# Cross-attention and feed-forward on one core: column-tiled projections behind the values, a third maximum in a score slot, fp32 queries, and a VectorE sum of three tiles

## The chip, the cores and the metric

The kernel runs on one core of one Trainium2 chip. The metric is device time in microseconds, the median of several executions. TensorE (PE in the profile) does the matmuls, VectorE (DVE), ScalarE (ACT) and GpSimd (POOL) the rest of the arithmetic, and SyncE (SP) issues all DMAs.

## The reference

```python
x = x + xattn(layernorm(x), ctx, ...)          # x [1, 2048, 256], ctx [1, 1601, 192]
#   q = LN(x, g) @ Wq ; k, v = split(ctx @ Wkv) ; 16 heads of 64 ; a null key and value in front
#   attn = softmax(q k^T / 8) (2048 x 1602) ; out = LN((attn @ v) @ Wout, g_out)
x = x + ffn(layernorm(x))                      # 3 layers with weights +1/-1: 512->1024->1024->256, relu
```

## The kernel before

The work has three stages. A **head** (to 97 us) transposes the context and x, projects all values to a scratch tensor in HBM and makes keys, queries and row maxima for the first pair of heads. Then come eight **pairs** of heads, 0 to 7. A tail does the output projection, both layer norms and the feed-forward layers.

A pair has four query blocks of 512 (qb 0 to 3) times 13 key tiles of 128, so 52 steps (STEPS), two in each of 26 cycles (CYCLES). In a step TensorE makes the scores of one key tile against one query block for both heads in a slot ps_s[s % 2] (`scores`, 4 products: hi x hi, lo x hi, hi x lo, and the shift by the row maximum). ScalarE takes the exponential into one of 8 ring slots of `prob`. One cycle later `values` multiplies it with the values, the two heads as two column tiles of the array, into ps_o[qb % 2]. GpSimd sums the 13 `prob` tiles of a block (`add`, 12 adds, counted by `sums_made`); a ring slot is written again only when values and sum have read it.

Besides, TensorE needs the row maximum of the scores ahead of time: 64 maxima jobs a pair (`maxima`, 2 heads x 402 keys each, into ps_x), read by VectorE's reduce_max at L990. SA_THREE lists the 12 cycles that have three such jobs instead of two; they stand before, between and behind the two score steps ("pre", "mid", "post"). All wait for `x_free`, VectorE's count of maxima read, since ps_x is one buffer.

Spare jobs use the idle one of the two ps_o banks: keys ("K", 4 a pair) and queries ("Q", 4) of the next pair, the transposition of the maxima ("MX", 4) and the sums of a block over partitions ("L", 4). K_AT, Q_AT, MX_AT and L_AT give their cycles. K, Q and MX are in list "F" and stand ahead of the values; L stands behind them. After a K or Q job ScalarE rounds the result to fp32r (kh, qh), and VectorE makes the remainder (kl, ql) and frees the bank. Keys are one fp32 product over 128 + 66 rows; queries are three fp32r products of split weights and split x (wq_hi, wq_lo, x_hi, x_lo), two halves each.

Every engine runs its instructions in program order, written out by these plans; nothing reorders them. VectorE's order within a cycle is: maxima, remainders of F jobs, reciprocal of a block's sums (RECIP_AT). In the last pair it also turns the ffn weights w0 and w2 (cycle 10) and does the first output block's layer norm (cycles 21 and 24, y0), whose roots GpSimd takes behind its adds i = 1 and 5 of block 3. All DMA issues stand in one order on SP's queue.

Of the kernel before, what the change touches and what calls it, by code (L numbers as in the profile page):

```python
# [21 lines left out]
P = 128  # L22
# [26 lines left out]
YC, SUMS = 4, KT - 1  # L49
# [11 lines left out]
SPLIT_WQ_AT = 4  # L61
SA_THREE = {2, 3, 5, 6, 8, 9, 11, 12, 15, 16, 19, 22}
# [4 lines left out]
def plan_pair(first, last):  # L67

    plan = [{"pre": [], "mid": [], "post": [], "F": [], "L": []} for _ in range(CYCLES)]
# [4 lines left out]
    for c in range(CYCLES):  # L74
        for where in ("pre", "mid", "post") if c in SA_THREE else ("pre", "post"):
            if x < len(stream):
                plan[c][where].append((x, stream[x]))
                x += 1
    y = 0
    for c in range(CYCLES):  # L80
# [3 lines left out]
        for qb in range(QB):  # L84
            if MX_AT[qb] == c and not (last and qb == 0):
                jobs.append(("MX", 1 if qb == 0 else 0, qb))
        for job in jobs:
            plan[c]["F"].append((y, job))
            y += 1
        if last and c in C_AT:  # L90
            plan[c]["F"].append((x, ("C", 0, C_AT.index(c))))
            x += 1
        for qb in range(QB):
            if L_AT[qb] == c and not (first and qb == QB - 1):
                plan[c]["L"].append((y, ("L", -1 if qb == QB - 1 else 0, qb)))
                y += 1
# [9 lines left out]
def plan_head():  # L106
# [42 lines left out]
def y_before(plan, step):  # L149

    c = step // 2 + 1
    jobs = [job for i in range(c) for job in plan[i]["F"] + plan[i]["L"]] + plan[c]["F"]
    return sum(job[0] != "C" for _, job in jobs)


def freed_by(s):

    return SUMS * (s // KT) + max(s % KT, 1)
# [24 lines left out]
def xattn_ffn_kernel(nc, x, ctx_in, mask, g_norm, null_kv, wq, wkv, wout, g_out, k0, k1, k2, s0, s1, s2, out):  # L183
# [5 lines left out]
    with ExitStack() as es:  # L189
# [31 lines left out]
        mx = sb("mx", [P, 2, 8])  # L221
# [6 lines left out]
        wq_hi, wq_lo = sb("wq_hi", [P, DC, P], F32R), sb("wq_lo", [P, DC, P], F32R)  # L228
# [15 lines left out]
        x_hi = sb("x_hi", [P, DC, SEQ], F32R)  # L244
        x_lo = sb("x_lo", [P, DC, SEQ], F32R)
# [12 lines left out]
        acc = [sb(f"acc{r}", [P, 2, QW]) for r in range(2)]  # L258
        end_all = at[""]
# [25 lines left out]
        otb = sb("otb", [P, PAIRS, QW], region="tail0")  # L285
# [64 lines left out]
        wq_rounded, wq_split, x_rounded = sem("wq_rounded"), sem("wq_split"), sem("x_rounded")  # L350
# [5 lines left out]
        sums_made = sem("sums_made")  # L356
# [31 lines left out]
        def x_count(j, pair):  # L388
# [3 lines left out]
            return X_PAIR * pair[0] + HEAD_X + j  # L392

# [50 lines left out]
        def _(sp):  # L444
# [164 lines left out]
        def _(gp):  # L609
# [27 lines left out]
            gp.wait_ge(init, 8)  # L637
# [3 lines left out]
            def add(n, u, qb, kt):  # L641
# [861 lines left out]
```

## Time and profile before

| | |
|---|---|
| median of 3 runs | 1498.97 us (1498.4 to 1501.85) |
| profiled execution | 1499.41 us, span 1497.6 us |
| PE busy | 1409.3 us, 94% |
| DVE busy | 727.2 us, 49% |
| ACT busy | 636.4 us, 42% |
| POOL busy | 994.7 us, 66% |
| granted TensorE clock, mean | 0.990 |

Busy time is the sum of an engine's instructions, so a nearly full TensorE still can hold short waits and changes of array shape, which the view in order of time shows. Line numbers L... are those of the kernel before.

### The profile page before, as it was taken

Reading aid. Unit: us, or ns where it says so; the run is one execution under the profiler, and the core shown is the slowest. Engines: PE = TensorE matmul, PEld = TensorE weight load, DVE = VectorE, ACT = ScalarE, POOL = GpSimd, SP = SyncE. Lnnn points to the kernel's source line nnn. Section 1 sums busy time; section 2 is a strip of 40 time slices with the busy share of each in tenths; the row PEclk is TensorE's granted clock in tenths of the full one; section 3 lists DMA queues with packets and bytes.
Section 4 is the critical chain, followed back from the end, with each engine's and each line's share of the span. In section 5 each row is a group of like instructions: output and inputs, shape, how many; then the busy total and the mean of one; then the engine's idle time right before and its main releaser. Section 6 shows DMA issues by size and latency. Waiting matters only on the chain.

```text
span 1497.6 us, 23014 instructions
## 1 busy us (share of the span) xinstructions
PE 1409.3 (94%) x7748; PEld 780.9 (52%) x7748; DVE 727.2 (49%) x988; ACT 636.4 (42%) x768; POOL 994.7 (66%) x505
## 2 busy tenths in 40 slices
PE   6989999999999999999999999999988996999998
PEld 3334454445445444554454445444543553877877
DVE  6534544554545455445544455445445346444542
ACT  4234444444444444454444444444443443232232
POOL 2027789788977987898789778978897757101100
PEclk9999999999999999999999999999999998999999
DMA  5240001000100110001001000100040220101000
GB/s 144 77 129 1 16 15 45 16 15 16 50 10 15 30 39 16 15 23 44 15 16 47 16 16 15 45 16 15 16 152 15 72 71 22 65 14 56 14 14 14
DMA packets 55020, 54.01 MB, mean 36 GB/s; under 512 B 13745, under 2 KB 41332, under 8 KB 54900
## 3 DMA queue, kind: packets, MB, share of 16 engines
q1 hardware_dynamic: 54900, 52.50, 11.1%
q8 instruction: 64, 1.05, 0.3%
q14 instruction: 56, 0.46, 0.1%
HBM read 34.79 MB, written 17.56 MB: 35 GB/s over the span
## 4 chain that ended last, share of the span: by engine, by line
PE 76%; DVE 15%; issue 3%; POOL 2%; DMA 1%; ACT 1%; SPq 1%; DVEq 0%; ACTq 0%; POOLq 0%
PE ps_o L1360 24%; PE ps_s L1347 13%; DVE mxh L990 13%; PE ps_x L1233 12%; PE ps_x L1446 7%; PE ps_s L1446 4%; PE ps_o L1286 3%; PE ps_s L1408 3%; PE ps_o L1274 2%; POOL acc L649 2%; PE ps_o L1301 2%; PE ps_o L1275 1%; PE ps_s L1216 1%; PE ps_s L1218 1%; DVE y L1055 1%
## 5 line engine op out<-in xcount | busy, mean ns | idle before, releaser
L649 POOL TENSOR_TENSOR acc<-acc,prob 128x1024 f32<-128x1024 f32 x352 | 838.0, 2381 | 135.4 <-ACT prob L833 109.8
L990 DVE TENSOR_REDUCE mxh<-ps_x 128x2 f32<-128x804 f32 x512 | 510.3, 997 | 498.5 <-PE ps_x L1233 498.1
L833 ACT ACTIVATE prob<-ps_s,keybias 128x1024 f32<-128x1024 f32 x416 | 451.5, 1113 | 476.1 <-PE ps_s L1347 469.6
L1360 PE MATMUL ps_o<-prob,vp 128*64 128x512 f32 x1664 | 404.0, 606 | 1.6 <-DMA vp<-v_scratch 1.6
L1233 PE MATMUL ps_x<-kh,qh 64*128 64x402 f32 x1024 | 220.7, 427 | 49.1 <-DVE mxh L990 43.6
L1233 PEld LDWEIGHTS ps_x<-kh,qh 64*128 64x128 f32 x1024 | 96.7, 185 | 313.6 <-DVE mxh L990 198.4
L1360 PEld LDWEIGHTS ps_o<-prob,vp 128*64 128x64 f32 x1664 | 101.3, 136 | 187.3 <-issue 166.4
L649 POOL TENSOR_TENSOR acc<-prob 128x1024 f32<-128x1024 f32 x32 | 76.3, 2384 | 137.1 <-ACT prob L833 136.7
L1347 PE MATMUL ps_s<-shift,one_sel 64*128 64x512 f32 x832 | 166.9, 395 | 0.0
L1347 PE MATMUL ps_s<-ql,kh 64*128 64x512 f32 x832 | 166.4, 394 | 0.0
L1347 PE MATMUL ps_s<-qh,kh 64*128 64x512 f32 x832 | 165.6, 393 | 0.0
L1347 PE MATMUL ps_s<-qh,kl 64*128 64x512 f32 x832 | 165.6, 392 | 0.0
L703 POOL TENSOR_TENSOR cve<-cmv,epscol 128x1 f32<-128x1 f32 x24 | 5.2, 215 | 140.2 <-DVE cmv L1118 114.2
L1347 PEld LDWEIGHTS ps_s<-shift,one_sel 64*128 64x128 f32 x832 | 79.7, 186 | 17.5
L1347 PEld LDWEIGHTS ps_s<-ql,kh 64*128 64x128 f32 x832 | 79.3, 185 | 17.1
L1347 PEld LDWEIGHTS ps_s<-qh,kh 64*128 64x128 f32 x832 | 79.6, 186 | 12.2 <-ACT prob L833 4.9
L1347 PEld LDWEIGHTS ps_s<-qh,kl 64*128 64x128 f32 x832 | 79.0, 185 | 4.8
L1446 PE MATMUL ps_x<-h0hi,w 128*128 128x512 f32 x160 | 64.3, 402 | 0.0
L1446 PE MATMUL ps_x<-h0lo,w 128*128 128x512 f32 x160 | 62.4, 390 | 0.0
L758 ACT ACTIVATE s_sb<-ps_o 128x512 f32<-128x512 f32 x31 | 18.6, 600 | 68.8 <-PE ps_o L1301 68.8
L885 ACT ACTIVATE hf<-ps_x,scol 128x512 f32<-128x512 f32 x44 | 30.1, 685 | 32.7 <-PE ps_x L1446 30.4
L1408 PE MATMUL ps_s<-wo_sb,otb 128*128 128x256 f32 x192 | 43.4, 379 | 0.0
(152 smaller groups left out, 1180.2 us busy)
## 6 DMA issues: line engine op xcount, KB each, us to landing
rb<-r_scratch SPq DMA_DIRECT2D x64, 128.0 KB, 2.9
o_scratch<-o_sb SPq DMA_DIRECT2D x32, 256.0 KB, 2.1
otb<-o_scratch SPq DMA_DIRECT2D x4, 2048.0 KB, 8.0
v_scratch<-vsb SPq DMA_DIRECT2D x13, 512.0 KB, 3.2
vp<-v_scratch SPq DMA_DIRECT2D x8, 832.0 KB, 4.7
xs<-in_x SPq DMA_DIRECT2D x4, 512.0 KB, 6.7
xres<-in_x SPq DMA_DIRECT2D x1, 2048.0 KB, 12.7
out<-obuf SPq DMA_DIRECT2D x8, 256.0 KB, 2.1
```

The lines of the kernel that those rows point to most:

```text
L649: gp.tensor_tensor(a, so_far, prob[:, slot(u, s), :, :], ALU.add).then_inc(sums_made, 1)
L833: act.activation(prob[:, slot(u, s), :, :], ps_s[s % S_BUFS][:, :, :], ACT.Exp, bias=keybias[:, kt:kt + 1], scale=SCALE).then_inc(p_made, 1)
L885: act.activation(hf[j % 2][:, :], ps_f[j % 3], ACT.Relu, scale=scale).then_inc(h_made, 1)
L990: dve.reduce_max(mxh[:, :, qt, quarter], ps_x[:, :, 0:MXW], AX.X).then_inc(x_free, 1)
L1233: last = pe.matmul(ps_x[:, g, 0:MXW], qh[u][rows(g), (4 * qb + qt) * P:(4 * qb + qt + 1) * P], kh[u][rows(g), quarter * MXW:(quarter + 1) ...
L1274: pe.matmul(ps[:, 0:KCH], wkp0[nu][:, :], cT0[:, cols], start=True, stop=False)
L1286: last = pe.matmul(ps[:, :], w[:, half, :], part[:, half, cols], start=(k == 0), stop=(k == len(terms) - 1))
L1301: last = pe.matmul(ps[rows(g), :], ones[:, :], acc[qb % 2][:, g, :], start=True, stop=True)
L1347: last = pe.matmul(ps_s[s % S_BUFS][:, g, :], left[rows(g), cols], right[rows(g), qs], start=(left is kh[u] and right is qh[u]), stop=(lef ...
L1360: last = pe.matmul(ps_o[qb % 2][rows(g), :], vp[u][:, kt, rows(g)], prob[:, slot(u, s), g, :], start=(kt == 0), stop=(kt == KT - 1))
L1408: last = pe.matmul(ps_c[t % 2][:, 0:DIM], otb[:, k, t * P:(t + 1) * P], wo_sb[:, k, :], start=(k == 0), stop=(k == PAIRS - 1))
L1446: last = pe.matmul(ps_f[j % 3], weights[:, k, m * P:(m + 1) * P], part[:, k, :], start=(k == 0 and part is hi), stop=(k == depth - 1 and p ...
```

## The change

Five things change together.

1. The third maxima job of a cycle goes into score slot ps_s[0], behind both score steps and the second maximum ("bank" in place of "mid"). It waits for the exponential of the first step (`p_made`), and the next cycle's first scores wait for VectorE's reading of it. The list of cycles with three is new: 7, 13, 20, 21 in place of 5, 11, 16, 19. In the head the jobs alternate between ps_x and ps_s[0].
2. K, Q and MX jobs now stand behind the values, with L, in list "spare". They are written as two column tiles of 64, as the values are.
3. Queries are one fp32 product of unsplit weights and x (2 halves x 2 column tiles). The roundings and splits of the weights (ScalarE, GpSimd) and x_lo (VectorE, head) go. In the head all four query jobs stand ahead of the maxima.
4. MX is a matmul of mx, padded to 64 columns, with the identity.
5. Of each block's 13 tiles, VectorE sums three neighbours (`add_three`, one instruction a head, 2 a block) into acc_d, and GpSimd adds 10 times instead of 12, acc_d last. The first of the three is tile 4 or, where the ring would wrap, 5 or 6 (`d_first`). The two instructions stand at the end of VectorE's work of two neighbouring cycles: 4 and 5, 10 and 11, 18 and 19 in even pairs (17 and 18 in odd), 23 and 24 in even pairs (24 and 25 in odd).

otb moves to another place in SBUF, and the transposed x is one fp32 tensor xT.

```diff
-SA_THREE = {2, 3, 5, 6, 8, 9, 11, 12, 15, 16, 19, 22}
+SA_THREE = {2, 3, 6, 7, 8, 9, 12, 13, 15, 20, 21, 22}
...
+def d_first(u, qb):
+
+    kt = 4
+    while (STEPS * u + KT * qb + kt) % RING > RING - 3:
+        kt += 1
+    return kt
+
+
+def sums_of(u, qb):
+
+    d = d_first(u, qb)
+    order = [kt for kt in range(KT) if not d <= kt < d + 3]
+    return order + ["D"]
...
+            def add_three(n, u, qb, g, first):
+
+                b = blocks(n, qb)
+                s = KT * qb + d_first(u, qb)
+                dve.wait_ge(p_made, S_BUFS + STEPS * n + s + 3)
+                if not (first and qb == 0):
+                    before = sums_of(u, qb - 1) if qb else sums_of(1 - u, QB - 1)
+                    dve.wait_ge(sums_p, 1 + SUMS_P * (b - 1) + before.index("D"))
+                dve.reduce_sum(acc_d[:, g, :], prob[:, slot(u, s):slot(u, s) + 3, g, :].rearrange("p r q -> p q r"),
+                               AX.X).then_inc(sums_d, 1)
...
                     for qb in range(QB):
                         if RECIP_AT[qb] == c and not (first and qb == 3):
                             invert(n - 1 if qb == 3 else n, qb, first and qb == 0)
+                        for g in range(2):
+                            if c == (KT * qb + d_first(u, qb) + 2) // 2 + 1 + g:
+                                add_three(n, u, qb, g, first)
...
-                    pe.matmul(ps[:, 0:KCH], wkp0[nu][:, :], cT0[:, cols], start=True, stop=False)
-                    pe.matmul(ps[:, 0:KCH], wkp1[nu][:, :], cT1[:, cols], start=False, stop=True).then_inc(y_job_made, 1)
+                    for g in range(2):
+                        pe.matmul(ps[rows(g), 0:KCH], wkp0[nu][:, rows(g)], cT0[:, cols], start=True, stop=False)
+                    for g in range(2):
+                        last = pe.matmul(ps[rows(g), 0:KCH], wkp1[nu][:, rows(g)], cT1[:, cols], start=False, stop=True)
+                    last.then_inc(y_job_made, 1)
...
-                    terms = [(w, k, part) for w, part in ((wq_hi, x_hi), (wq_hi, x_lo), (wq_lo, x_hi)) for k in range(DC)]
-                    for k, (w, half, part) in enumerate(terms):
-                        last = pe.matmul(ps[:, :], w[:, half, :], part[:, half, cols], start=(k == 0), stop=(k == len(terms) - 1))
+                    for k in range(DC):
+                        for g in range(2):
+                            last = pe.matmul(ps[rows(g), :], wqp[:, k, rows(g)], xT[:, k, cols], start=(k == 0), stop=(k == DC - 1))
...
                 for c in range(CYCLES):
+                    taken = plan[c - 1]["bank"] if c else []
                     for j, job in plan[c]["pre"]:
-                        maxima(j, job, pair)
+                        pe.wait_ge(x_free, x_count(j, pair) - len(taken))
+                        maxima(j, job, pair, ps_x)
+                    for j, job in taken:
+                        pe.wait_ge(x_free, x_count(j, pair) + 1)
                     scores(n, u, 2 * c)
-                    for j, job in plan[c]["mid"]:
-                        maxima(j, job, pair)
                     scores(n, u, 2 * c + 1)
                     for j, job in plan[c]["post"]:
-                        maxima(j, job, pair)
-                    for j, job in plan[c]["F"]:
-                        if job[0] == "C":
-                            attn_out_0(job[2], j)
-                        else:
-                            spare(c, j, job, pair)
+                        pe.wait_ge(x_free, x_count(j, pair))
+                        maxima(j, job, pair, ps_x)
+                    for j, job in plan[c]["bank"]:
+                        pe.wait_ge(p_made, S_BUFS + STEPS * n + 2 * c + 1)
+                        maxima(j, job, pair, ps_s[0])
+                    for j, i in plan[c]["C"]:
+                        attn_out_0(i, j)
...
-                    for j, job in plan[c]["L"]:
+                    for j, job in plan[c]["spare"]:
                         spare(c, j, job, pair)
```

Besides, in every engine's program the old lists "F" and "L" are now one list "spare", read behind the values.

TensorE, cycle 3 of the first pair, from the second maximum to the next cycle's first. Before (L1233 maxima, L1347 scores, L1274 and L1275 keys, L1360 values; x2 stands for the two heads):

```order
L1233 MATMUL ps_x<-kh_79,qh_77 128x402 x2
L1347 MATMUL ps_s<-qh_77,kh_79 128x512 x2
L1347 MATMUL ps_s<-qh_77,kl_80 128x512 x2
L1347 MATMUL ps_s<-ql_78,kh_79 128x512 x2
L1347 MATMUL ps_s<-shift_81,one_sel 128x512 x2
L1233 MATMUL ps_x<-kh_79,qh_77 128x402 x2
L1274 MATMUL ps_o<-cT_84,wkp_1_74 128x416
L1275 MATMUL ps_o<-cT_85,wkp_1_76 128x416
L1360 MATMUL ps_o<-prob,vp_93 64x512 x4
L1233 MATMUL ps_x<-kh_79,qh_77 128x402 x2
```

Now, from the second step's scores on (L1242 maxima, L1362 scores, L1375 values, L1284 and L1286 keys):

```order
L1362 MATMUL ps_s<-qh_75,kh_77 128x512 x2
L1362 MATMUL ps_s<-qh_75,kl_78 128x512 x2
L1362 MATMUL ps_s<-ql_76,kh_77 128x512 x2
L1362 MATMUL ps_s<-shift_79,one_sel 128x512 x2
L1242 MATMUL ps_x<-kh_77,qh_75 128x402 x2
L1242 MATMUL ps_s<-kh_77,qh_75 128x402 x2
L1375 MATMUL ps_o<-prob,vp_90 64x512 x4
L1284 MATMUL ps_o<-cT_81,wkp_1_72 64x416 x2
L1286 MATMUL ps_o<-cT_82,wkp_1_74 64x416 x2
L1242 MATMUL ps_x<-kh_77,qh_75 128x402 x2
```

The maximum ahead of the second step's scores has gone behind the one in ps_x and into ps_s, and the keys have gone behind the values and are 64 columns wide.

VectorE, cycles 4 to 6 of the first pair. Before (L968 is the remainder of the keys, jobs of cycles 3, 5 and 6; L990 maxima):

```order
L968 TENSOR_TENSOR kl_90<-ps_o,kh_89 128x416
L990 TENSOR_REDUCE mxh<-ps_x 128x2 x5
L968 TENSOR_TENSOR kl_90<-ps_o,kh_89 128x416
L990 TENSOR_REDUCE mxh<-ps_x 128x2 x3
L968 TENSOR_TENSOR kl_90<-ps_o,kh_89 128x416
```

Now (L975 remainder, L997 maxima, L1027 the sum of three tiles):

```order
L975 TENSOR_TENSOR kl_87<-ps_o,kh_86 128x416
L997 TENSOR_REDUCE mxh<-ps_x 128x2 x2
L1027 TENSOR_REDUCE acc_d<-prob 128x512
L997 TENSOR_REDUCE mxh<-ps_x 128x2 x2
L975 TENSOR_TENSOR kl_87<-ps_o,kh_86 128x416
L1027 TENSOR_REDUCE acc_d<-prob 128x512
L997 TENSOR_REDUCE mxh<-ps_x 128x2 x2
L997 TENSOR_REDUCE mxh<-ps_s 128x2
L975 TENSOR_TENSOR kl_87<-ps_o,kh_86 128x416
```

In cycle 5 the second sum stands between the remainder of that cycle's keys and the first maximum of cycle 6.

## Rows read from the trace of the kernel before

**Rows 1.** The page: busy time of TensorE; the chain that ended last, by engine.

```profile
PE 1409.3 (94%) x7748; PEld 780.9 (52%) x7748; DVE 727.2 (49%) x988; ACT 636.4 (42%) x768; POOL 994.7 (66%) x505
...
PE 76%; DVE 15%; issue 3%; POOL 2%; DMA 1%; ACT 1%; SPq 1%; DVEq 0%; ACTq 0%; POOLq 0%
```

**Rows 2.** The waits, whole span: us in total, times, longest.

```profile
PEld ps_x L1233 <- DVE mxh L990: 198.4, 275, 6.0
...
ACT prob L833 <- POOL acc L649: 6.4, 11, 0.7
```

**Rows 3.** In order of time: a cycle of three maxima with queries. Start, us, engine, line.

```profile
442.75 0.45 PE L1233 MATMUL ps_x<-kh,qh 64*128 64x402 f32 x2
...
444.29 0.45 PE L1233 MATMUL ps_x<-kh,qh 64*128 64x402 f32 x2 [0.17 <-DVE mxh L990]
...
445.83 0.45 PE L1233 MATMUL ps_x<-kh,qh 64*128 64x402 f32 x2 [0.16 <-DVE mxh L990]
...
446.21 0.73 PE L1286 MATMUL ps_o<-x_hi,wq_hi 128*128 128x512 f32 x2
...
447.80 1.94 PE L1360 MATMUL ps_o<-prob,vp 128*64 128x512 f32 x8
...
448.54 0.69 DVE L978 TENSOR_TENSOR ql<-ps_o,qh 128x512 fp32r<-128x512 f32 x1 [1.22 <-ACT qh L740]
...
449.67 0.45 PE L1233 MATMUL ps_x<-kh,qh 64*128 64x402 f32 x2
```

**Rows 4.** The chain in order of time: keys; a cycle of two; one with sums.

```profile
428.67 0.90 PE ps_o L1274 x2
429.57 0.70 PE ps_o L1275 x2
...
460.93 0.38 PE ps_x L1233 x2
...
465.21 0.40 PE ps_x L1233 x2
...
470.55 0.86 PE ps_o L1301 x4
```

**Rows 5.** In order of time: a cycle of two, first maximum and both exponentials.

```profile
319.69 0.45 PE L1233 MATMUL ps_x<-kh,qh 64*128 64x402 f32 x2
...
321.20 2.12 ACT L833 ACTIVATE prob<-ps_s,keybias 128x1024 f32<-128x1024 f32 x2 [0.79 <-PE ps_s L1347]
```

**Rows 6.** In order of time: the cycle behind a sums job.

```profile
395.56 0.45 PE L1233 MATMUL ps_x<-kh,qh 64*128 64x402 f32 x2
395.76 0.60 ACT L758 ACTIVATE s_sb<-ps_o 128x512 f32<-128x512 f32 x1 [2.24 <-PE ps_o L1301]
```

**Rows 7.** The tile mxh on VectorE: duration in ns, min/median/max.

```profile
L990 DVE TENSOR_REDUCE mxh<-ps_x x512: 957/997/1000, 40.5 to 1185.9; 128x2 f32<-128x804 f32 x171
L993 DVE TENSOR_REDUCE mx<-mxh x32: 185/185/186, 77.3 to 1187.0; 128x8 f32<-128x32 f32 x32
```

**Rows 8.** In order of time: the last pair and its end.

```profile
1120.52 0.20 DVE L1001 RECIPROCAL r<-s 128x8 f32<-128x8 f32 x1 [4.76 <-DMA s<-s_scratch]
...
1221.76 10.01 DVE L1055 TENSOR_SCALAR y<-y,y0mv,y0rs 128x256 f32<-128x256 f32 x4 [10.28 <-POOL y0rs L678]
...
1237.84 17.28 POOL L649 TENSOR_TENSOR acc<-acc,prob 128x1024 f32<-128x1024 f32 x7
...
1255.20 0.42 DVE L1146 TENSOR_TENSOR ylo<-ps_o,yhi 128x256 fp32r<-128x256 f32 x1 [7.40 <-POOL acc L649]
```

**Rows 9.** In order of time: the head, a query job and two maxima.

```profile
29.42 0.83 ACT L806 ACTIVATE x_hi<-ps_s,gcol 128x256 fp32r<-128x256 f32 x2
...
31.26 0.70 PE L1286 MATMUL ps_o<-x_hi,wq_hi 128*128 128x512 f32 x2 [1.08 <-issue]
...
82.16 0.45 PE L1233 MATMUL ps_x<-kh,qh 64*128 64x402 f32 x2
...
83.77 0.45 PE L1233 MATMUL ps_x<-kh,qh 64*128 64x402 f32 x2
```

More of the change, by code:

```diff
@@ L48 @@
 S_BUFS = 2
[L49 removed]
+YC, SUMS_P, SUMS_D = 4, 10, 2
 assert STEPS % 2 == 0 and (STEPS - RING // 2) % RING == 0
@@ L74, in plan_pair @@
     for c in range(CYCLES):
-        for where in ("pre", "mid", "post") if c in SA_THREE else ("pre", "post"):
+        for where in ("pre", "post", "bank") if c in SA_THREE else ("pre", "post"):
             if x < len(stream):
@@ L86, in plan_pair @@
                 jobs.append(("MX", 1 if qb == 0 else 0, qb))
+            if L_AT[qb] == c and not (first and qb == QB - 1):
+                jobs.append(("L", -1 if qb == QB - 1 else 0, qb))
         for job in jobs:
-            plan[c]["F"].append((y, job))
+            assert c not in (0, 7, 13, 20)
+            plan[c]["spare"].append((y, job))
             y += 1
         if last and c in C_AT:
-            plan[c]["F"].append((x, ("C", 0, C_AT.index(c))))
+            assert x >= len(stream)
+            plan[c]["C"].append((x, C_AT.index(c)))
             x += 1
[L93 to L96, printed above, removed]
     return plan, x, y
@@ L113, in queries @@
         return [("XT", 2 * c), next(values), ("XT", 2 * c + 1), next(values), ("Q", c), next(values)]
-    order += queries(0) + queries(1)
+    for c in range(4):
+        order += queries(c)
     for j in range(16):
         order += [("SA", 0, j), next(values)]
-        if j in (5, 11):
-            order += queries(2 if j == 5 else 3)
     for j in range(HEAD_SA):
@@ L143, in spare_bank, with freed_by @@
     ended = sum(c > (KT * (qb + 1) - 1) // 2 + 1 for qb in range(QB - 1))
-    if c == 0:
-        return 0, -1
     return 1 - ended % 2, ended
 def y_before(plan, step):
[L151 to L158, printed above, removed]
+    return sum(len(plan[i]["spare"]) for i in range(step // 2 + 1))
+def d_first(u, qb):
[7 more added lines that the diff above has]
+    return order + ["D"]
+def freed_by(u, s):
+    qb, kt = s // KT, s % KT
+    order = sums_of(u, qb)
+    if kt not in order:
+        return "D", SUMS_D * (qb + 1)
+    return "P", SUMS_P * qb + max(order.index(kt), 1)
 def plan_chain():
@@ L392, in x_count, with head_x @@
             return X_PAIR * pair[0] + HEAD_X + j
+        def head_x(j):
+            return ps_s[0] if j % 2 else ps_x
         def y_count(j, pair):
@@ L678, in body @@
                             gp.tensor_tensor(y0rs[r][:, :], y0var[r][:, :], minus_half[:, :], ALU.pow).then_inc(y0_root, 1)
-                    if qb == 0 and not last:
-                        split_weights(n + 1)
                     if qb == 0 and not first:
@@ L980, in rest_of_queries, with maxima @@
                 dve.sem_inc(y_job_free, 1)
-            def maxima(j, job, pair):
+            def maxima(j, job, pair, ps):
                 dn, qb, i = job
@@ L1072, in body @@
                 for c in range(CYCLES):
-                    for where in ("pre", "mid", "post"):
+                    for where in ("pre", "post", "bank"):
                         for j, job in plan[c][where]:
-                            maxima(j, job, pair)
-                    for j, job in plan[c]["F"]:
+                            maxima(j, job, pair, ps_s[0] if where == "bank" else ps_x)
+                    for j, i in plan[c]["C"]:
+                        statistics_of_block_0(i, j)
+                    for j, job in plan[c]["spare"]:
                         if job[0] == "K":
@@ L1218, in project_v, with maxima @@
                     pe.matmul(ps_v[h % 2], cT1[:, keys], wv1[:, cols], start=False, stop=True).then_inc(vh_made, 1)
-            def maxima(j, job, pair):
+            def maxima(j, job, pair, ps):
                 dn, qb, i = job
@@ L1232, in maxima @@
                 for g in range(2):
-                    last = pe.matmul(ps_x[:, g, 0:MXW], qh[u][rows(g), (4 * qb + qt) * P:(4 * qb + qt + 1) * P],
+                    last = pe.matmul(ps[:, g, 0:MXW], qh[u][rows(g), (4 * qb + qt) * P:(4 * qb + qt + 1) * P],
                                      kh[u][rows(g), quarter * MXW:(quarter + 1) * MXW], start=True, stop=True)
@@ L1392, in body @@
                             values(n - 1, 1 - u, s, plan, pair)
-                    for j, job in plan[c]["L"]:
+                    for j, job in plan[c]["spare"]:
                         spare(c, j, job, pair)
```

114 lines of the change are left out of this document (50 added, 64 removed).

## The prediction

> **What bounds the kernel now.** I read the page first. TensorE is busy for 94% of the span and carries 76% of the chain that ended last [rows 1], so the sum is made along TensorE's own stream. Then the waits: what TensorE waits for is VectorE's maximum, 198.4 us before weight loads of L1233, and ScalarE waits for GpSimd's sums only 6.4 us in all [rows 2]. So GpSimd does not set the time; TensorE and, where there are three maxima in a cycle, VectorE do.
>
> One cycle with three maxima and a query job [rows 3] lasts from 442.75 to 449.67, 6.92 us. The second maximum starts 1.54 us behind the first and the third 1.54 behind the second: both write ps_x, which VectorE must have read. The job takes 1.59 (446.21 to 447.80), the values 1.87. The others [rows 4]: a cycle of two maxima and no job takes 4.28 (460.93 to 465.21); one of three maxima and a sums job takes 5.34 up to the end of its values (465.21 to 470.55) and 0.86 for the job; a key job takes 0.90 + 0.70 = 1.60. A plan of 26 cycles has 10 of two maxima alone (4.28), 4 of two with a transposition (a quarter of 0.86 more, 0.21), 4 of three with sums (6.20), and 8 of three with a key or query job (6.93): 42.8 + 18.0 + 24.8 + 55.4 = 141.0 us a pair of heads.
>
> **The change, part by part.** *Third maximum.* It leaves the place between the two score steps, where it costs 5.34 - 4.28 = 1.06, and stands behind the second maximum in score slot 0. There it waits for the first exponential. Exp A starts 1.51 us after the cycle's first maximum (319.69, 321.20) and lasts half of 2.12, or up to 1.12 alone [rows 5], so it ends at 2.62 and the matmul starts at 2.67. From a maximum that had waited to what follows is 0.38 (445.83 to 446.21), then 1.87 of values: 4.92. So a third maximum now costs 0.64, and 0.42 is saved at each of 12 cycles.
> *Jobs behind the values.* A query job was 6 single-pass matmuls; now it is 2 fp32 matmuls on two column tiles, which is the form of two sums jobs: 2 x 0.86 = 1.72, against 1.59. A key job is 2 x 416/512 x 0.86 = 1.40 against 1.60. Four of each: -0.3 us a pair. The transposition, 128 columns in that form, is 0.21, as before. The splits of the query weights (ScalarE, GpSimd) are off the path and I cost their removal at nothing; TensorE's stream hides them.
> New cycle lengths, no wait counted: two 4.29, two with transposition 4.50, two with keys 5.69, two with queries 6.01; three 4.92, with sums 5.78, with keys 6.32, with queries 6.64. The new plan has 6, 4, 1, 3 and 4, 4, 3, 1 of them: 25.7 + 18.0 + 5.7 + 18.0 + 19.7 + 23.1 + 19.0 + 6.6 = 135.8. That would save 5.2 us a pair.
> *What VectorE gives back.* Before, the remainder of a job (ql, kl) lay beside the values. Now the job ends where the next cycle begins. A copy of a column-tiled job starts 0.20 us into the next cycle and takes 0.60 [rows 6]; ql takes 0.69 [rows 3]. So the remainder of a query job ends at 0.20 + 0.60 + 0.03 + 0.69 = 1.52, that of a key job at 1.34, and VectorE, which works in order, only then reads the first maximum (997 ns, [rows 7]), planned for 0.49 to 1.50. The second maximum then starts at 2.58 or 2.40 in place of 2.15. In a cycle of three this disappears in the wait for exp A; in cycles 4 and 17, of two, it costs 0.25 and 0.43 and 0.1 more each, because what follows a maximum that waited starts 0.38 behind it, not 0.28; 0.9 a pair.
> *The sum of three tiles.* It is new, 1536 elements into 512. The nearest rows are the other reduces: 804 elements take 997 ns, and 32 elements in SBUF 185 ns [rows 7], a slope of 1.05 ns an element, so 1.77 us. Below: 1.6 (without the fixed part). Above: if it had to wait for GpSimd's adds, as the 128x256 tensor_scalar of L1055 does, which takes 2.50 us each beside them (10.01 for four, [rows 8]), it would be near 3.9. I take 1.77, because L993, also a reduce out of SBUF, took 185 to 186 ns in 32 of 32 cases, with GpSimd adding most of the time.
> Beside a cycle of two without a job it is hidden: the second maximum is read by 3.53, the sum ends at 5.3, the next first maximum is read at 6.3, which is 2.0 into the next cycle, before 2.15. That cover is only 0.1 thick. Behind a job it is not hidden. In cycles 5 and 11 of every plan, and 19 where the slots are those of an even pair, VectorE's order is remainder, sum, next maximum. Cycle 6: the second maximum can start at 1.34 + 1.77 + 1.01 + 0.05 = 4.17, 2.02 late, of which 0.34 was the wait for exp A anyway: 1.67. Cycle 12, behind queries and a reciprocal of 0.20: 2.06. Cycle 20, even pairs: 1.86. Cycle 25: 0.2. Together 5.8 us in an even pair, 3.9 in an odd one.
> The step queued behind all this is TensorE's second maximum and, behind it, values and job; nothing else is waiting. GpSimd has two adds fewer per block (2.47 us each, [rows 8]), which matters only at the end.
> Pairs: even 135.8 + 0.9 + 5.8 = 142.5, odd 135.8 + 0.9 + 3.9 = 140.6. Against 141.0: +1.5 for each of 4 even pairs (0, 2, 4, 6), -0.4 for each of 3 odd ones: +4.8 us.
> *Last pair.* Its first cycles wait for a DMA in SP's queue: the reciprocal starts behind 4.76 us idle [rows 8], at a time that the loads set. That stays, and with it the 5 us ahead of it. Cycles 6 to 16 have 7 cycles of three, none with a job: -0.5 each; w0 and w2 on VectorE (about 7 us) now have a sum of 1.8 ahead of them but one maximum less to hold up behind them: together -2.4.
> *Head.* A maximum and half of a value tile follow each other every 1.61 us (82.16, 83.77, [rows 9]), waiting for VectorE. With two buffers it is TensorE's own 0.38 + 0.86, and 0.15 for the change of shape (the values' 1.87 less 2 x 0.86) = 1.39. That is 0.22 less, 22 times: -4.8. A query job waits for x_lo: x_hi ends at 30.25, the job starts at 31.26; now it starts at about 30.3, four times: -3.7. Against it: the query jobs 0.13 to 0.25 longer each, and seven groups of jobs with two changes of shape each, 0.12 to 0.15 apiece: +2.9. Head: -5.6.
> *End.* GpSimd's adds of the last block end the attention: ylo waits 7.40 us for them (1255.20), behind 17.28 us for seven adds [rows 8]. Two adds fewer in that block, and the second root now stands behind step 8's add. I follow it: first root unchanged, three of the four tensor_scalars of L1055 blocked (not four), second root near 1235.5 (was 1237.9), y made at 1245, VectorE's last sum at 1247, GpSimd's last add at 1249.6 in place of 1255.1: -5.0, with 1.5 either way.
> **Sum**: +4.8 - 2.4 - 5.6 - 5.0 = -8.2. The profiled execution took 1499.41 us, with a span of 1497.6; the median of the three runs is 1498.97, 0.4 lower. I forecast 1491.0 (1491.2 rounded).
>
> **A rule against the change.** L1055 shows that a VectorE instruction beside GpSimd's adds can last as long as an add, and L993 that a reduce does not [rows 7, 8]. The Trainium skill (VectorE: DVE Perf Modes, section Rules for kernel authors) says that a tensor_reduce on a hot path runs at 1x and should be restructured; at the page's 0.96 GHz 1536 elements are 1.60 us, an estimate by which the sum would come to about 4 us less than mine. SBUF — State Buffer, section Who interferes with whom, adds that a tensor_reduce never contends for the shared port pair on trn2; by that rule the trace agrees, with its 185 ns.
>
> **The rivals.**
> 1. *Sum slower than 1.77 us* (the other side). Each 0.1 us costs about 0.35 in an even pair and 0.3 in an odd one, 2.4 us over eight pairs; beyond 1.9 the thin cover is gone, and each 0.1 costs 5 to 6. At 2.05 us the kernel is back at 1503. At 3.9, blocked by GpSimd, it is 1491 + 3 + 20 x 5.9 = about 1612. For it: 512 results of only 3 inputs each, and a step of 4 KB between inputs, for which no row exists. Against: L993 reduces groups of 4.
> 2. *The sums hide.* If the remainder and the sum did not stand in TensorE's way (say TensorE reaches the second maximum later than I reckon), the pair would take 135.8 + 0.9: 1491 - 35 = 1456. Against it: 1.54 us between maxima is already VectorE's read and nothing else [rows 3], so the order must show.
> 3. *The third maximum gains nothing*: if matmuls into slot 0 waited for both exponentials of the cycle (another 1.06), three would cost 1.70 in place of 0.64, 93 cycles x 1.06 = +98, less what hides; 1560 or more. The wait names only the first step, so I give it little.
> 4. *Nothing but the ends*: the pairs come out where they were, to 0.1 us, and head, last pair and end are gained: 1486. That lies inside my range.
>
> **How the numbers follow.** My forecast with its neighbours (rival 4 included) 0.74, rival 1 from 2.0 us up 0.17, rival 2 0.05, rival 3 0.04. Within the forecast, each pair is uncertain by 1 us from start times read to 0.05, that is 7, the head by 3, the end by 1.5: 1483 to 1499. For 8 in 10 I reach into rival 1 up to about 2.1 us, 1505, and down to 1478. A difference under 0.3% (4.5 us) can't be told from no change: below 1494.5 is faster. Forecast side: 0.56 faster, 0.17 same, 0.01 slower; rival 1: 0.03 same, 0.14 slower; rival 2 faster; rival 3 slower. Faster 0.61, same 0.20, slower 0.19.
>
> **What the profile will show.** acc_d's reduce near 1.77 us, 64 of them. In a cycle of three without a job, 4.9 us from first maximum to first maximum, with the third 2.7 behind the first. In cycles 6 and 12 a wait of about 2 us of TensorE for VectorE; the wait of L1233's weight loads elsewhere mostly gone. No wait of ylo for GpSimd above 2 us more than y made. Query jobs 1.72, key jobs 1.40. I am wrong if acc_d is over 2 us, if cycles 6, 12 and 20 are no longer than their like, or if column-tiled fp32 matmuls of 128 rows and new weights each time take more than the 0.86 of a sums job.

## The result: 32 us slower

The changed kernel takes 1531.84 us (median of 4 runs, 1530.98 to 1534.15) against 1499.84 for the kernel before on the same chip: ratio 1.0215, 95% interval 1.0197 to 1.0233. Its profiled span is 1529.2 us, 31.6 over the 1497.6 of before. So it is slower; that it is slower by more than 2% the interval leaves open. The forecast was 1491.0, faster; both sign and range missed.

The page of the changed kernel, busy time of each engine and the chain that ended last:

```profile
PE 1412.7 (92%) x7972; PEld 777.8 (51%) x7972; DVE 823.8 (54%) x1036; ACT 628.6 (41%) x760; POOL 836.9 (55%) x434
...
PE 73%; DVE 9%; ACT 7%; issue 5%; POOL 3%; DMA 1%; SPq 1%; DVEq 0%; ACTq 0%; POOLq 0%
```

Its waits, whole span (total us, times, longest):

```profile
PEld ps_x L1242 <- DVE mxh L997: 155.3, 149, 7.6
...
ACT prob L845 <- DVE acc_d L1027: 49.4, 19, 9.7
```

and the new instruction, by its tile acc_d (ns, min/median/max):

```profile
L1027 DVE TENSOR_REDUCE acc_d<-prob x64: 1857/1909/1928, 118.5 to 1281.7; 128x512 f32<-128x1536 f32 x64
```

Set beside [rows 1, 2]: the waits for the maxima did fall in number, from 275 to 149, but not in total as hoped (198.4 to 155.3), so the ones left are long. A wait that did not exist before is new: ScalarE's exponential waits 49.4 us for acc_d, since it overwrites a ring slot that the sum still reads. The sum takes 1.91 us, not 1.77.

Where the 31.6 us arose, from the starts of the first scores of each pair: the eight pairs went from 1138.6 to 1173.0 us (+34.4; I had +2.4), the head from 97.32 to 93.98 (-3.3; I had -5.6), the end from 261.7 to 262.2 (+0.5; I had -5.0). Inside the pairs, most cycle lengths came out as reckoned: two 4.28, keys 5.68, queries 6.00, three 4.84 to 4.98, with sums 5.78, with keys 6.31. Cycles 4, 13 and 17 came out 0.15 to 0.25 longer than reckoned. Three kinds missed by more: cycle 6 (forecast 8.0) took 8.25 in even pairs and 9.95 in odd ones, cycle 12 (8.7) took 10.4 to 10.6, and cycle 20 of even pairs (6.8) took 7.0 to 8.7.

This is cycle 6 of pair 3 in the changed kernel, TensorE in order of time. Each line gives start, us, engine, source line, operation and shapes, and in brackets the idle time before it with what ended it:

```profile
564.53 0.45 PE L1242 MATMUL ps_x<-kh,qh 64*128 64x402 f32 x2
...
566.43 0.41 PE L1362 MATMUL ps_s<-shift,one_sel 64*128 64x512 f32 x2
568.88 0.45 PE L1242 MATMUL ps_x<-kh,qh 64*128 64x402 f32 x2 [2.04 <-DVE mxh L997]
569.17 0.41 PE L1242 MATMUL ps_s<-kh,qh 64*128 64x402 f32 x2
569.50 3.62 PE L1375 MATMUL ps_o<-prob,vp 128*64 128x512 f32 x8
```

and VectorE and ScalarE in the same microseconds:

```profile
565.20 0.59 DVE L975 TENSOR_TENSOR kl<-ps_o,kh 128x416 fp32r<-128x416 f32 x1 [2.82 <-ACT kh L747]
566.01 1.91 DVE L1027 TENSOR_REDUCE acc_d<-prob 128x512 f32<-128x1536 f32 x1 [0.23 <-DVE kl L975]
567.84 0.98 DVE L997 TENSOR_REDUCE mxh<-ps_x 128x2 f32<-128x804 f32 x1
```

```profile
567.96 2.12 ACT L845 ACTIVATE prob<-ps_s,keybias 128x1024 f32<-128x1024 f32 x2 [2.80 <-DVE acc_d L1027]
```

VectorE works remainder, sum, maximum, as the prediction had it, and TensorE stands 2.04 us. What the prediction had not: the eight matmuls of the values behind this wait take 3.62 us, where they otherwise take 1.94. The windows of the trace give the reason; their last three columns are granted clock, DMA share and GB/s:

```profile
566.50:569.50 3.00, 0.96 (x8) 0.37 (x4) 2.46 (x3) 1.54 (x2) 0.27 (x1) 1.00 0.00 0
569.50:573.00 3.50, 3.50 (x12) 1.05 (x12) 1.77 (x2) 0.58 (x1) 3.42 (x2) 0.51 0.02 5
607.10:610.50 3.40, 3.40 (x12) 1.07 (x12) 1.90 (x2) 0.00 (x0) 3.24 (x3) 0.50 0.23 68
```

The granted clock is 1.00 before and 0.50 behind the wait, that is 1.2 GHz in place of 2.4, for 3.4 us; 1.7 us of work is lost each time. The third line is cycle 12 of the same pair, behind a wait of 2.42:

```profile
606.86 0.55 PE L1242 MATMUL ps_x<-kh,qh 64*128 64x402 f32 x2 [2.42 <-DVE mxh L997]
```

The Trainium skill (TensorE: Matmul & The Clock Gate, section Part 1) names the same two levels. Below, such a stretch at half clock is called a fall. The changed kernel has 14 falls before its last pair: 12 in cycles 6, 12 and 20, and two in the first cycle of a pair (3 and 5). The kernel before has one (at 808.2). 13 x 1.7 = 22 us, an estimate, and two thirds of the whole loss.

### The profile page after: what moved, and what is told of

The parts are those of the page before. It is cut to its first block, busy times and chain, and to the rows that moved or that the text cites. A ratio compares the mean times of both kernels' runs of the same rounds, so it can differ in the third digit from the quotient of the medians.

```text
span 1529.2 us, 23430 instructions
## 1 busy us (share of the span) xinstructions
PE 1412.7 (92%) x7972; PEld 777.8 (51%) x7972; DVE 823.8 (54%) x1036; ACT 628.6 (41%) x760; POOL 836.9 (55%) x434
## 4 chain that ended last, share of the span: by engine, by line
PE 73%; DVE 9%; ACT 7%; issue 5%; POOL 3%; DMA 1%; SPq 1%; DVEq 0%; ACTq 0%; POOLq 0%
PE ps_o L1375 24%; PE ps_s L1362 13%; PE ps_x L1464 7%; PE ps_x L1242 6%; PE ps_s L1464 4%; PE ps_o L1295 4%; DVE mxh L997 4%; ACT prob L845 4%; PE ps_s L1426 3%; POOL acc L672 2%; PE ps_s L1242 2%; PE ps_o L1312 2%; PE ps_o L1284 2%; PE ps_s L1228 2%; PE ps_o L1286 2%
## 5 line engine op out<-in xcount | busy, mean ns | idle before, releaser
L672 POOL TENSOR_TENSOR acc<-acc,prob 128x1024 f32<-128x1024 f32 x256 | 610.3, 2384 | 331.5 <-ACT prob L845 316.0
L845 ACT ACTIVATE prob<-ps_s,keybias 128x1024 f32<-128x1024 f32 x416 | 442.1, 1112 | 331.7 <-PE ps_s L1362 280.7
L997 DVE TENSOR_REDUCE mxh<-ps_x 128x2 f32<-128x804 f32 x408 | 406.0, 995 | 319.2 <-PE ps_x L1242 310.0
L1375 PE MATMUL ps_o<-prob,vp 128*64 128x512 f32 x1664 | 421.6, 629 | 1.7 <-DMA vp<-v_scratch 1.7
L1242 PE MATMUL ps_x<-kh,qh 64*128 64x402 f32 x816 | 171.5, 416 | 72.3 <-DVE mxh L997 66.7
L1242 PEld LDWEIGHTS ps_x<-kh,qh 64*128 64x128 f32 x816 | 77.5, 186 | 255.2 <-DVE mxh L997 155.3
L1375 PEld LDWEIGHTS ps_o<-prob,vp 128*64 128x64 f32 x1664 | 103.7, 139 | 181.2 <-issue 155.7
L1362 PE MATMUL ps_s<-shift,one_sel 64*128 64x512 f32 x832 | 166.5, 395 | 0.0
L1362 PE MATMUL ps_s<-ql,kh 64*128 64x512 f32 x832 | 166.2, 394 | 0.0
L1362 PE MATMUL ps_s<-qh,kh 64*128 64x512 f32 x832 | 165.8, 394 | 0.0
L1362 PE MATMUL ps_s<-qh,kl 64*128 64x512 f32 x832 | 165.6, 393 | 0.0
L1027 DVE TENSOR_REDUCE acc_d<-prob 128x512 f32<-128x1536 f32 x64 | 121.9, 1905 | 2.4 <-DVE kl L975 1.3
L997 DVE TENSOR_REDUCE mxh<-ps_s 128x2 f32<-128x804 f32 x104 | 102.6, 987 | 5.2 <-PE ps_s L1242 5.2
L1362 PEld LDWEIGHTS ps_s<-shift,one_sel 64*128 64x128 f32 x832 | 79.5, 186 | 17.6
L1362 PEld LDWEIGHTS ps_s<-ql,kh 64*128 64x128 f32 x832 | 79.3, 186 | 17.4
L1362 PEld LDWEIGHTS ps_s<-qh,kh 64*128 64x128 f32 x832 | 79.6, 187 | 15.8 <-ACT prob L845 4.9
L672 POOL TENSOR_TENSOR acc<-acc,acc_d 128x1024 f32<-128x1024 f32 x32 | 75.8, 2369 | 20.4 <-DVE acc_d L1027 17.9
L985 DVE TENSOR_TENSOR ql<-ps_o,qh 128x512 fp32r<-128x512 f32 x32 | 22.1, 691 | 117.0 <-ACT qh L750 117.0
L1362 PEld LDWEIGHTS ps_s<-qh,kl 64*128 64x128 f32 x832 | 79.1, 186 | 8.9
L718 POOL TENSOR_TENSOR cve<-cmv,epscol 128x1 f32<-128x1 f32 x24 | 5.2, 216 | 139.9 <-DVE cmv L1130 113.9
```

What stands on the lines that cost most here:

```text
L672: gp.tensor_tensor(a, so_far, term, ALU.add).then_inc(sums_p, 1)
L845: act.activation(prob[:, slot(u, s), :, :], ps_s[s % S_BUFS][:, :, :], ACT.Exp, bias=keybias[:, kt:kt + 1], scale=SCALE).then_inc(p_made, 1)
L997: dve.reduce_max(mxh[:, :, qt, quarter], ps[:, :, 0:MXW], AX.X).then_inc(x_free, 1)
L1027: dve.reduce_sum(acc_d[:, g, :], prob[:, slot(u, s):slot(u, s) + 3, g, :].rearrange("p r q -> p q r"), AX.X).then_inc(sums_d, 1)
L1242: last = pe.matmul(ps[:, g, 0:MXW], qh[u][rows(g), (4 * qb + qt) * P:(4 * qb + qt + 1) * P], kh[u][rows(g), quarter * MXW:(quarter + 1) * ...
L1362: last = pe.matmul(ps_s[s % S_BUFS][:, g, :], left[rows(g), cols], right[rows(g), qs], start=(left is kh[u] and right is qh[u]), stop=(lef ...
```

## The experiments

Each result is the median of four executions, of seven for e8, with its ratio to the kernel before, which took 1499.9 us beside the first four runs and 1499.2 beside the last four.

**e1, the sum ahead of the remainder on VectorE.** The same instructions; only their order changes, so that the sum runs while ScalarE still copies the job.

```diff
+                    for qb in range(QB):
+                        for g in range(2):
+                            if c == (KT * qb + d_first(u, qb) + 2) // 2 + 1 + g:
+                                add_three(n, u, qb, g, first)
                     for j, job in plan[c]["spare"]:
...
-                        for g in range(2):
-                            if c == (KT * qb + d_first(u, qb) + 2) // 2 + 1 + g:
-                                add_three(n, u, qb, g, first)
```

> The changed kernel with one edit: VectorE's sum of three tiles stands ahead of the remainder of a key or query job in its cycle, not behind it. Theory A (order on VectorE): in cycles 5, 11 and 19 the sum then runs while TensorE does the values, and the next first maximum is read behind the remainder alone, at 2.4 to 2.6 us. Cycle 6 falls from 8.3 or 9.9 us to about 6.3, cycle 12 from 10.5 to about 6.7, cycle 20 of even pairs to 5.1; a pair takes about 137 us, the kernel about 1470. Rival B (the sum itself is too much work for VectorE, wherever it stands): the time stays within 10 us of 1531. Rival C (the waits lie on ScalarE, for the ring slot that the sum frees): also gone with the sum earlier, but then the wait of ScalarE for acc_d (49 us) must fall as the wait of TensorE does; this run can't tell C from A, the run without the sum and the one with refilled scores can help.

Measured: 1473.43 us, ratio 0.9824 (0.9808 to 0.9841). Cycle 6 takes 6.37, cycle 12 7.08, cycle 20 5.15. No clock drop is left before the last pair. So the change is 58 us away from a version that differs from it by the place of one instruction in VectorE's order.

What this run can't tell, whether VectorE's maximum or ScalarE's exponential holds TensorE (C above), the trace of the changed kernel can. In cycle 12 of pair 3 it is the maximum alone, since the exponential that waits for the sum is not the first one, which the third maximum needs:

```profile
603.62 1.11 ACT L845 ACTIVATE prob<-ps_s,keybias 128x1024 f32<-128x1024 f32 x1 [0.78 <-PE ps_s L1362]
605.93 1.11 ACT L845 ACTIVATE prob<-ps_s,keybias 128x1024 f32<-128x1024 f32 x1 [1.20 <-DVE acc_d L1027]
```

In cycle 6, shown above, both start when the sum ends and end together: the maximum is read by 568.82, and the first exponential ends near 569.07, an estimate from 567.96 and 1.11, while the third maximum starts at 569.17. Reading the maximum ahead of the sum would thus have left TensorE waiting for the exponential there; no run tries that order.

**e2, no sum on VectorE.** GpSimd adds all twelve.

```diff
-YC, SUMS_P, SUMS_D = 4, 10, 2
+YC, SUMS_P, SUMS_D = 4, KT - 1, 2
...
-    order = [kt for kt in range(KT) if not d <= kt < d + 3]
-    return order + ["D"]
+    return list(range(KT))
...
-                        for g in range(2):
-                            if c == (KT * qb + d_first(u, qb) + 2) // 2 + 1 + g:
-                                add_three(n, u, qb, g, first)
```

> The changed kernel without VectorE's sum: GpSimd adds all 13 tiles, 12 adds a block, as before the change; all else as changed. Theory A: the long cycles 6, 12 and 20 go, and GpSimd's 12 x 2.4 + 1.3 us a block is 120 of the 137 us of a pair, so it hardly holds anything up; about 1472 us. Rival D (GpSimd would be the bound once a pair is that short, which is what the sum on VectorE is for): ScalarE's wait for GpSimd rises from 6 us to 40 or more and the time is 1490 or above.

Measured: 1469.84 us, 0.9802 (0.9785 to 0.9818). The exponentials wait 1.5 us in all for GpSimd. Handing GpSimd's work to VectorE relieved an engine that did not bind.

**e3, the wait filled with work.** Ahead of the second maximum of cycles 6, 12 and, in even pairs, 20 (score steps 13, 25, 41) the eight score matmuls are issued three times, 16 more in each of 20 places. The last set overwrites the others, so the scores stay what they were. TensorE has more to do, and VectorE's order is that of the changed kernel.

```diff
-                for left, right, cols in ((kh[u], qh[u], ks), ...
+                times = 3 if s in (13, 25) or s == 41 and u == 0 else 1
+                for left, right, cols in times * ((kh[u], qh[u], ks), ...
```

> The changed kernel, with the scores of steps 13 and 25, and of step 41 in even pairs, made three times over into the same slot (1.85 us more of TensorE work each, the result is the same). It fills the time in which TensorE waits for VectorE in cycles 6, 12 and 20. Theory E (the waits cost more than their length, because TensorE's granted clock falls to 0.5 for 3.4 us behind them): the drops at cycles 6, 12 and 20 go, 14 of the 17 in the trace, each worth about 1.7 us; about 1510 us with more work. Rival F (the drops come of something else, such as the mean load): time 1531 or more, the drops stay.

Measured: 1514.55 us, 1.0097 (1.0080 to 1.0113): 17 us faster than the changed kernel with more work in it. The cycle that answers to the one shown above, TensorE in order of time:

```profile
556.48 0.45 PE L1242 MATMUL ps_x<-kh,qh 64*128 64x402 f32 x2
...
560.21 0.43 PE L1363 MATMUL ps_s<-shift,one_sel 64*128 64x512 f32 x2
560.85 0.45 PE L1242 MATMUL ps_x<-kh,qh 64*128 64x402 f32 x2 [0.21 <-DVE mxh L997]
561.14 0.41 PE L1242 MATMUL ps_s<-kh,qh 64*128 64x402 f32 x2
561.48 1.94 PE L1376 MATMUL ps_o<-prob,vp 128*64 128x512 f32 x8
```

The second maximum starts 4.37 us behind the first, as before (4.35), so VectorE is as late as it was; but the wait is 0.21 and the values take 1.94. This separates the two losses: being late, and being slow afterwards. None of the falls in cycles 6, 12 and 20 is left (12 of them, where the expectation counted 14), and one fall in all before the last pair (814.1, first cycle of pair 5). The first seven pairs take 1006.2 us against 1027.9, 21.7 less, which is what 13 falls at 1.7 come to. The last pair takes 4.4 more.

**e4, the jobs ahead of the values.** The order of the kernel before, in the form of the changed one.

```diff
+                    for j, job in plan[c]["spare"]:
+                        if job[0] in "KQ":
+                            spare(c, j, job, pair)
                     if c:
                         if c == 1:
...
-                        spare(c, j, job, pair)
+                        if job[0] not in "KQ":
+                            spare(c, j, job, pair)
```

> The changed kernel with the key and query jobs ahead of the values again, still as column tiles; transpositions and sums jobs stay behind. Theory A: the remainder (kl, ql) then lies beside the values as before the change, and the sum behind it ends in time or 0.3 us late; cycles 6 and 12 take 6.4 and 7.0, cycles 4 and 17 4.5 and no wait: a pair about 136.5, the kernel about 1467. Rival B: no gain, 1525 or more. Rival G (the place behind the values saves changes of shape, so the move ahead costs 0.2 us a job or more): 1480.

Measured: 1465.65 us, 0.9770 (0.9754 to 0.9786). The remainder again lies beside the values; cycles 4 and 17 are back at 4.50, cycle 6 takes 6.54, cycle 12 7.20. One fall is left before the last pair (505.9).

**e5, e4 and e1 together.**

> The changed kernel with both orders at once: key and query jobs ahead of the values on TensorE, and the sum of three ahead of the remainders on VectorE. Each alone took away the same thing, the moment at which TensorE waits some 2 us for VectorE and its clock drops (1473.4 and 1465.7 us). Theory that both cures act on the one stall: nothing adds up, 1462 to 1467 us, no clock drop inside the pairs. Rival, the two act on different losses and add up: 1465.7 - 58 = about 1407 us.

Measured: 1455.47 us, 0.9705 (0.9689 to 0.9721). They don't add up, so both cure the one stall. It is still 7 us below the range expected: e4 had short waits in cycles 6, 12 and 20, which are now 6.33, 6.63 and 4.9. With cycle 25 of pairs 2 and 4 about 1 us shorter, and e4's one fall gone, the first seven pairs take 11 us less.

**e6, e4 and e2 together.**

> The changed kernel with the jobs ahead of the values and all twelve adds of a block on GpSimd, none on VectorE. Theory that the sum of three only costs VectorE time that it lacks in cycles 6, 12 and 20 (6.54, 7.20, 5.31 us with it) and that GpSimd is not late: 0.2 + 0.5 + 0.3 us less in each pair, 6 us less in the last pair (cycles 5 and 11), 4 us more at the end, where GpSimd has two adds more: 1456 to 1460 us. Rival, GpSimd becomes the bound and the sum on VectorE earns something: 1466 us or more, with ScalarE waiting for acc over 20 us.

Measured: 1451.97 us (1450.98 to 1453.86), 0.9683 (0.9666 to 0.9699), the lowest of all, and below the range expected. Chain and engines by its page:

```profile
PE 1385.7 (96%) x7972; PEld 775.7 (53%) x7972; DVE 710.7 (49%) x972; ACT 627.2 (43%) x760; POOL 989.1 (68%) x498
...
PE 82%; ACT 8%; DVE 2%; issue 2%; POOL 2%; DMA 1%; SPq 1%; ACTq 0%; DVEq 0%; POOLq 0%
```

GpSimd at 68% of the span, against 55% in the changed kernel, still carries only 2% of the chain. Set against this run, the sum on VectorE gave e5 2.3 us over the first seven pairs (951.1 against 953.4) and took 5.4 in the last (145.4 against 139.9).

**e7, the kernel before with the third maximum in the score slot, nothing else.**

```diff
-                    for j, job in plan[c]["mid"]:
-                        maxima(j, job, pair)
                     scores(n, u, 2 * c + 1)
...
+                    for j, job in plan[c]["bank"]:
+                        pe.wait_ge(p_made, S_BUFS + STEPS * n + 2 * c + 1)
+                        maxima(j, job, pair, ps_s[0])
...
```

> The kernel before with one part of the change alone: the third maximum of a cycle stands behind the second in score slot 0, not between the two score steps. Working of the prediction: 0.42 us saved at each of 93 cycles, 39 us: 1461 us, cycles of three with a sums job 5.78 in place of 6.20. Rival: the third maximum gains nothing, since it waits for the exponentials: 1498 to 1502 us, or longer.

Measured: 1454.96 us (1454.32 to 1456.87), 0.9700 (0.9684 to 0.9716). This part alone is worth 44 us, not the 39 of the working: a cycle with sums takes 5.78 (was 6.20) as forecast, one with keys or queries 6.50 (was 6.93), and the first pair, where such a cycle took 7.07, gains 0.64 in each. The eight pairs are 42.8 us shorter, the last one 3.5 of it. TensorE in order of time in a cycle of three shows what is left of the wait:

```profile
379.19 0.35 PE L1233 MATMUL ps_x<-kh,qh 64*128 64x402 f32 x2
379.72 0.45 PE L1233 MATMUL ps_s<-kh,qh 64*128 64x402 f32 x2 [0.19 <-ACT prob L833]
380.10 1.94 PE L1360 MATMUL ps_o<-prob,vp 128*64 128x512 f32 x8
```

**e8, the sum over two tiles in place of three.**

```diff
-YC, SUMS_P, SUMS_D = 4, 10, 2
+YC, SUMS_P, SUMS_D = 4, 11, 2
...
-    order = [kt for kt in range(KT) if not d <= kt < d + 3]
+    order = [kt for kt in range(KT) if not d <= kt < d + 2]
...
-                dve.wait_ge(p_made, S_BUFS + STEPS * n + s + 3)
+                dve.wait_ge(p_made, S_BUFS + STEPS * n + s + 2)
...
-                dve.reduce_sum(acc_d[:, g, :], prob[:, slot(u, s):slot(u, s) + 3, g, :].rearrange("p r q -> p q r"),
+                dve.reduce_sum(acc_d[:, g, :], prob[:, slot(u, s):slot(u, s) + 2, g, :].rearrange("p r q -> p q r"),
```

> The changed kernel with a VectorE sum of two tiles a block in place of three (GpSimd adds the third): 1024 elements a reduce. At the measured 1.24 ns an element it takes 1.27 us in place of 1.91. If only the length of TensorE's wait counts: about 20 places of 0.63 us less, and 2.5 us more at the end: 1521 us. If the clock drops hang on the wait being near 2 us and go with it: 24 us less again, 1495 to 1500 us. If a result costs more than its inputs (512 results a reduce as before): reduce near 1.7 us, 1525 us and all drops still there.

Measured: 1495.20 us, 0.9969 (0.9958 to 0.9981). The reduce takes 1.23 us (1.177 to 1.255), 0.68 less. Over 18 places in the first seven pairs that is 12 us of waiting. The kernel gained 37, those pairs 33.9 (994.0 against 1027.9). The same cycle once more, TensorE:

```profile
555.17 0.45 PE L1242 MATMUL ps_x<-kh,qh 64*128 64x402 f32 x2 [1.39 <-DVE mxh L997]
555.46 0.41 PE L1242 MATMUL ps_s<-kh,qh 64*128 64x402 f32 x2
555.80 1.94 PE L1375 MATMUL ps_o<-prob,vp 128*64 128x512 f32 x8
```

Cycle 6 fell from 9.95 to 7.58, of which 0.68 is the shorter sum and 1.7 the clock. Of the 14 falls two are left before the last pair, at 306.7 and 805.0; 12 fewer are 20 us, an estimate, and with the 12 of waiting make 32 of the 33.9. The first of the two is in cycle 12 of pair 1:

```profile
305.25 0.46 PE L1242 MATMUL ps_x<-kh,qh 64*128 64x402 f32 x2 [1.75 <-DVE mxh L997]
...
305.81 2.86 PE L1375 MATMUL ps_o<-prob,vp 128*64 128x512 f32 x8
```

That cycle took 9.92, the same one of the next five pairs 8.20 to 8.22: the price of one fall, 1.7 us, within one kernel.

## Why the prediction was wrong

The runs make a ladder. Each step is the difference of two medians, the last against the changed kernel:

| from | to | us |
|---|---|---|
| before, 1499.2 | third maximum in the slot (e7), 1455.0 | -44.2 |
| e7 | and column tiles, fp32 queries, new list of cycles, two buffers in the head (e6), 1452.0 | -3.0 |
| e6 | and the jobs behind the values (e2), 1469.8 | +17.9 |
| e2 | and the sum of three on VectorE, 1531.8 | +62.0 |

The step from e7 to e6 bundles four parts that no run takes apart.

**The step that failed** is "Together 5.8 us in an even pair, 3.9 in an odd one". It took the price of a wait of TensorE to be its length. Behind waits of 2 us in the stream TensorE's granted clock fell to half for 3.4 us, and each fall cost 1.7 us more, 13 more times than before. e3 shows it by filling the waits, e8 by shortening them; in both nearly all falls went and the time with them. The waits themselves came out as forecast: against e6, which has neither the sum nor a remainder in their way, cycles 6 and 12 and the even pairs' cycle 20 are 57 us longer over the first seven pairs. Less 20 for their 12 falls that is 37, where 5.8 and 3.9 make 35. No rival of mine had this mechanism. A row that could have warned me was in the trace of before. TensorE in order of time, at the start of pair 5, and the windows ahead of and behind the wait:

```profile
807.76 0.45 PE L1233 MATMUL ps_x<-kh,qh 64*128 64x402 f32 x2 [1.81 <-issue]
```

```profile
805.00:808.20 3.20, 1.39 (x10) 0.49 (x8) 0.13 (x1) 0.20 (x1) 3.04 (x3) 1.00 0.42 100
808.20:811.60 3.40, 3.40 (x20) 2.45 (x16) 1.00 (x1) 1.11 (x1) 1.99 (x1) 0.51 0.03 10
```

It is TensorE's longest wait in pairs 1 to 6 and stands ahead of its only fall there; the cycle behind it took 5.88 in place of 4.28. I forecast new waits of this size at some 18 places and never asked what stood behind the one that was there.

The sum, for its part, was mis-sized. It takes 1.91, not 1.77, so cycles 6 and 20 where the clock held took 8.25 and 7.0 to 7.1 in place of 7.99 and 6.78, and cycle 12 less 1.7 for its fall 8.8 in place of 8.69. I drew a slope of 1.05 ns an element through two rows; the ratio of the larger row alone, 997 ns for 804 elements or 1.24, would have given 1.905 (997/804 x 1536). By the Trainium skill (VectorE: DVE Perf Modes, section Rules for kernel authors) I had reckoned 1.60, an estimate; the measurement decides against 1.60 and 1.77 alike. Rival 1 (a slower sum) had the direction, but its 2.4 us for each 0.1 gives only 3 us for 0.14.

**Third maximum.** Right, and more than forecast: 44 us in place of 39 (e7). Rival 3, that it gains nothing, is out.

**Jobs behind the values.** I gave this 0.9 us a pair, in cycles 4 and 17. It costs 2.4 (138.1 in e2 against 135.7 in e6): cycle 4 rose by 0.55 and cycle 17 by 0.69, where I had 0.35 and 0.53. Cycles 12, 13 and 20 rose by 0.45, 0.26 and 0.2: "In a cycle of three this disappears in the wait for exp A" did not hold. Over the first seven pairs the move costs 17.1 us, where I had 6.3; 4.4 of these lie in cycles 6, 12 and 20 and are in the 37 above. Column tiles themselves cost nothing: jobs took the times of the forecast.

**Last pair.** Forecast -2.4, measured +1.2. "That stays", said of the reciprocal's wait, was wrong:

```profile
1152.40 0.20 DVE L1010 RECIPROCAL r<-s 128x8 f32<-128x8 f32 x1 [6.36 <-DMA s<-s_scratch]
```

It stands 30.6 us into the pair, 28.4 before [rows 8]. GpSimd's last add of the block waits for the exponentials of the last tiles, then adds acc_d, and only then normalises; SP's store of that output, and the loads queued behind it, start 2.4 us later in the pair (10.3 in place of 7.9). In e6, without the sum, cycles 5 and 11 take 10.2 and 10.7 in place of 12.1 and 13.9. TensorE is also at half clock for 17 us in this pair, 10 before; what that costs there was not worked out.

**End.** Forecast -5.0, measured +0.5. What I forecast of the adds came in part: ylo waits 2.5 us, not 7.4, and from the first root to ylo it is 31.8 us in place of 34.8. GpSimd in order of time around the first root:

```profile
1245.76 2.39 POOL L672 TENSOR_TENSOR acc<-acc,prob 128x1024 f32<-128x1024 f32 x1 [7.01 <-ACT prob L845]
1248.29 2.36 POOL L672 TENSOR_TENSOR acc<-acc,acc_d 128x1024 f32<-128x1024 f32 x1
1250.61 1.29 POOL L679 TENSOR_TENSOR o_sb<-o_sb,rb 128x512 f32<-128x512 f32 x1
1251.87 2.38 POOL L672 TENSOR_TENSOR acc<-prob 128x1024 f32<-128x1024 f32 x1
1254.33 0.23 POOL L694 TENSOR_SCALAR y0var<-y0mv 128x4 f32<-128x4 f32 x1
```

The add of acc_d closes block 2 and stands ahead of the root: 2.4 us that I left out with "first root unchanged". The root is 4.2 us later in the pair than before, 1.2 of which the pair itself has lost already, so that what is gained behind it (3.1 us) is paid ahead of it. e5, with the sum, and e6, without it, need 262.8 and 263.0 us from the last scores to the end, so the sum gains 0.2 there.

**Head.** Forecast -5.6, measured -3.3. A maximum with half a value tile takes 1.44 us (two of them from 71.62 to 74.50), not 1.39, which is 1.1 us over 22. The first query job takes 1.87 (31.28 to 33.15), 0.41 more than the 1.46 before (31.26 to 32.72), where I had 0.13 to 0.25 more; and TensorE's wait ahead of it fell by 0.87, where I had its start 0.96 earlier.

Two things stay open. What decides whether the clock falls is not the wait's length alone. The same cycle of pair 4 in the changed kernel has the same wait as pair 3, and no fall:

```profile
714.02 0.45 PE L1242 MATMUL ps_x<-kh,qh 64*128 64x402 f32 x2 [2.04 <-DVE mxh L997]
714.31 0.40 PE L1242 MATMUL ps_s<-kh,qh 64*128 64x402 f32 x2
714.64 1.94 PE L1375 MATMUL ps_o<-prob,vp 128*64 128x512 f32 x8
```

And cycle 25 with the step into the next pair lasts 4.3 us in some pairs and 5.7 to 7.2 in others in every kernel; the row above at 807.76 is one such place. What holds TensorE there was not followed up.

## What to carry to other kernels

If TensorE bounds the kernel, price a new wait of it at its length plus what the clock may do behind it: here 2 us of waiting cost 3.7 where the clock fell, so look in the profile for the stretches at half clock, and for what stood ahead of them, before adding any wait of their size. Work taken from an engine that carries 2% of the chain earned next to nothing here (2.3 us over seven pairs in e5, lost again in the last). On an engine that hands buffers back to the bounding one the place of the new work in the order decides: the same sum cost 62 us behind a remainder (against e2) and 3.6 us ahead of it (e1 against e2). When a change bundles parts, test the parts alone: one of the five here was worth 44 us and the bundle lost 32.

## What the hardware showed that I had not expected

- TensorE's granted clock fell to 0.50 for 3.4 us behind waits of 1.75 to 2.52 us in an otherwise full stream, in some cases and not in others with the same wait.
- 320 matmuls that add nothing, put ahead of the waits, made the kernel 17 us faster.
- A reduce of 3 tiles to 1 on VectorE takes 1.91 us for 1536 elements and 1.23 for 1024. That is 1.24 and 1.20 ns an element, as with the maxima's reduce (1.24), whose 804 elements lie in PSUM and give two results [rows 7]: in these three, neither the number of results nor the 4 KB step between inputs shows.
